# Five changes in a 15-layer hybrid network: direct fp32 down products, a reworked first attention, causal attention by four heads, zero matmuls at stage ends, counts inverted beside a projection

## The edit

Of the expert units, each third one (L0: tiles 1, 4, ...; the others: counted from the last unit, shared ones left out) multiplies the unsplit value with an unsplit copy of the down weights, as one fp32 product. In L0, ScalarE applies the relu to the value of such a unit in place.

```diff
@@ moe_setup @@
+    sb("wd_whole", shapes["wd"] if glu else [128, DIRECT_OF_L0, 128])
...
+    loads.append((t["wd_whole"][:], w["wd"] if glu else w["wd"][:, 1::3, :]))
@@ moe @@
-        def by_vector(u):
-            return not glu or u % 3 == 2
+        def direct(u):
+            b, n, tile = place(u)
+            return tile % 3 == 1 if not glu else tile >= 0 and (UNITS - 1 - u) % 3 == 0
...
-                third = (u + 1) // 3
-                if by_vector(u):
-                    pe.wait_ge(s.low_dve, third if glu else u + 1)
-                else:
-                    pe.wait_ge(s.low_pool, u + 1 - third)
+                if direct(u):
+                    if u < FUSED:
+                        pe.wait_ge(s.hid, weighed(u))
+                    else:
+                        pe.wait_ge(s.relued, relued(u))
+                    whole = t["wd_whole"][:, tile if glu else tile // 3, :]
+                    nc.tensor.matmul(out_ps[:, b % 2, :], whole, held[:, u % HELD, :], start=False,
+                                     stop=(n == NT - 1)).then_inc(s.out, 1)
+                    return
+                pe.wait_ge(s.low_pool if glu else s.low_dve, splits_before(u) + 1)
...
                 for u in highs:
-                    high_part(u)
+                    if not direct(u):
+                        high_part(u)
+                    elif u >= FUSED:
+                        act.wait_ge(s.fused, u - FUSED + 1)
+                        value = held[:, u % HELD, :]
+                        nc.scalar.activation(value, value, ACT.Relu).then_inc(s.relued, 1)
...
-                if by_vector(u):
+                if direct(u) or not glu:
                     continue
...
-                    if by_vector(u):
+                    if not glu and not direct(u):
                         low_part(u)
```

```diff
@@ program, wave_attention @@
+        wave = wave_params(nc, ctx, sub_params(a, "L0_attn_a_"))
         with nc.Block() as block:
             @block.sync
             def _(sp):
                 sp.dma_start(x[:], x_dram).then_inc(s.loaded, 16)
                 sp.dma_start(own[:], own_dram).then_inc(s.loaded, 16)
+                with nc.allow_non_contiguous_dma("parameters"):
+                    wave.issue(sp)
                 sp.wait_ge(s.loaded, 32)
...
+        def by_vector(i, n):
+            return i >= SUBS - 1 and n % 2 == 1
...
         @block.sync
         def _(sp):
-            for to, source in loads:
-                sp.dma_start(to, source).then_inc(s.loads, 16)
             for item in beside:
                 item.issue(sp)
...
+            pool.wait_ge(s.exp_in, 1)
             for g in range(2):
                 for j in range(4):
                     part = perm[:, g, 64 * g + 16 * j:64 * g + 16 * j + POS]
...
+            pool.wait_ge(s.weighted, 2 * (NB - 2))
             for item in beside:
                 item.clear(pool)
...
                 for n in range(count):
-                    take_weights(i, n)
+                    if not by_vector(i, n):
+                        take_weights(i, n)
...
+            def take_weights(i, n):
+                if n < len(stretches(i)) and by_vector(i, n):
+                    to, ps = take(dve, i, n)
+                    V.tensor_copy(to, ps).then_inc(s.moved_dve, 1)
```

```diff
+def padded_stacks(nc, ctx, name, base):
+    q, zero = base.q, base.zero
+    k = ctx.enter_context(nc.sbuf_tensor(f"{name}_k", [128, SLOTS_OF_STACK, 2, 2, SEQ], BF16))
...
+    def clear(pool):
+        pool.memset(k[:], 0.0).then_inc(s.cleared, 1)
+        pool.memset(one[:], 1.0).then_inc(s.cleared, 1)
...
+                to = k[64 * r:64 * r + 64, slot, r] if z else q[64 * r:64 * r + 64, slot]
...
+def causal_attention(nc, name, scratch, v_all, target, w, stacks, beside=(), split=()):
...
+                    mm = nc.tensor.matmul(bank(use + i)[:, 0:keys], qs[:, g, pair, q * 128:(q + 1) * 128],
+                                          ks[:, g, r, pair, kh * TB:kh * TB + keys], start=True, stop=not diagonal,
+                                          skip_group_check=True)
...
+                for r in range(2):
+                    mm = nc.tensor.matmul(s_ps[:, use % 2, r, off:TB], ks[:, g, r, pair, kt * 128:(kt + 1) * 128],
+                                          qs[:, g, pair, half * TB + off:(half + 1) * TB],
+                                          start=True, stop=True, skip_group_check=True)
+                mm.then_inc(s.sc, 1)
...
+                nc.scalar.activation(qs[MAXROW:BEYOND, G % SLOTS_OF_STACK, :, half * TB:(half + 1) * TB],
+                                     s_ps[MAXROW:BEYOND, use % 2], ACT.Copy).then_inc(s.s_read, 1)
...
+                if m < M0:
+                    dve.wait_ge(s.second, m + 1)
+                    slot, end = SECONDS - 1 - m % SECONDS, running.shape[-1] - m // SECONDS
+                    V.tensor_tensor_scan(running[:, slot, end - keys // 2:end], bank(m)[:, 0:keys // 2],
+                                         second[:, m % SECONDS, 0:keys // 2], LOWEST, ALU.max, ALU.max).then_inc(s.ring_read, 1)
+                else:
+                    dve.wait_ge(s.ring, use + 1)
+                    V.reduce_max(halves[:, q // 4, 2 * (j % 2 * 4 + q % 4) + j // 2, kh:kh + 1], ring[:, use % 3, 0:keys],
+                                 AX.X).then_inc(s.ring_read, 1)
...
+                V.tensor_copy(parts[:, :, 0], nmax[:]).then_inc(s.chain, 1)
...
+                V.tensor_tensor(parts[:, :, 2], nrest[:], parts[:, :, 1], ALU.subtract).then_inc(s.chain, 1)
@@ program @@
-                attention(nc, f"a{n}", scratch, v_all, target, w, stacks, beside, split)
+                (causal_attention if w["causal"] else attention)(nc, f"a{n}", scratch, v_all, target, w, stacks, beside,
+                                                                 split)
...
-        attend(12, xn, x, r["L3_attention"], stacks, [pre3], [pre3], [pre_l])
+        attend(12, xn, x, r["L3_attention"], padded, [pre3], [pre3],
+               [Beside(padded.issue, None, padded.landed), Beside(None, pre_l.clear, None)])
```

```diff
@@ norm @@
+            if "zero" in con:
+                if center:
+                    pe.wait_ge(s.copied, 1)
+                for _ in range(3 * no * nt - 1):
+                    nc.tensor.matmul(c_ps[:, 0, :], con["zero"][:, 0:128], con["zero"][:], start=True, stop=True)
@@ project @@
+            pe.wait_ge(s.taken, 1)
+            for _ in range(3 if add else 5):
+                nc.tensor.matmul(out_ps[:, 0, :], zero[:, 0:128], zero[:], start=True, stop=True)
@@ inverse_counts (beside a projection), pooled_mix @@
+        op.tensor_copy(inv[:], count[:]).then_inc(s.inverted, 1)
+        engine.wait_ge(s.inverted, 1)
+        op.reciprocal(inv[:], inv[:]).then_inc(s.inverted, 1)
...
-            for _ in range(84):
+            for _ in range(46):
...
-            V.tensor_copy(t1[:], count[:]).then_inc(s.setup, 1)
-            dve.wait_ge(s.setup, 1)
-            V.reciprocal(inv[:], t1[:]).then_inc(s.setup, 1)
-            dve.wait_ge(s.setup, 2)
+            dve.wait_ge(counts.s.inverted, 2)
```

More of the change, by code:

```diff
@@ L502, in wait_weighed, with relued, last_user, high_slot @@
                 engine.wait_ge(s.fused, u - FUSED + 1)
-        def by_vector(u):
-            return not glu or u % 3 == 2
+        def direct(u):
+            b, n, tile = place(u)
+            return tile % 3 == 1 if not glu else tile >= 0 and (UNITS - 1 - u) % 3 == 0
+        def relued(u):
+            return sum(direct(v) for v in range(FUSED, u + 1))
+        def last_user(k):
+            return [v for v in range(UNITS) if not direct(v)][k]
+        def high_slot(u):
+            return splits_before(u) % (EARLY + 1)
+        def splits_before(u):
+            return sum(not direct(v) for v in range(u))
         def steps_of(lead):
@@ L514, in low_of_held @@
         def low_of_held(engine, u, part):
-            whole, high = held[0:part, u % HELD, :], held_high[0:part, u % (EARLY + 1), :].bitcast(F32)
+            whole, high = held[0:part, u % HELD, :], held_high[0:part, high_slot(u), :].bitcast(F32)
             if glu:
@@ L966, in _ @@
             with nc.allow_non_contiguous_dma("rows of heads of 8"):
+                for item in constants:
+                    if item.issue:
+                        item.issue(sp)
                 stacks.empty(sp, slice(0, SLOTS_OF_STACK), s.emptied)
@@ L992, in _ @@
                 sp.wait_ge(s.stored1, stored[1])
+                for item in constants:
+                    if item.issue:
+                        item.landed(sp)
         @block.gpsimd
@@ L1690, in project @@
+def project(nc, name, src, outs, zero, split=(), also=None):
     n_out, nk = len(outs), len(src)
@@ L1846, in sb @@
             return ctx.enter_context(nc.sbuf_tensor(f"{name}_{n}", shape, dt))
-        count = sb("count", [128, SEQ], I32)
-        inv = sb("inv", [128, SEQ])
+        inv = counts.inv
         one = sb("one", [128, SEQ])
@@ L1889, in pooled_mix @@
```

(56 more changed lines are left out.)

563 lines of the change are left out of this document (519 added, 44 removed).

## What the kernel has to compute

```python
    def moe(x):                      # L0: relu; L1, L2, L3: silu(gate) * up
        hid = act(x @ W1[e] + b1[e]) * weight_of(token, e)
        return sum_over_e(hid @ W2[e] + weight_of(token, e) * b2[e])
    ...
    pooled_q = jnp.cumsum(q, axis=1) / scale          # scale = 1, 2, ..., S
    pooled_k = jnp.cumsum(pooled_q * k, axis=1) / scale
    x = x + pooled_k * v
    ...
    dots = jnp.einsum('bhid,bhjd->bhij', q, k) * scale      # 16 heads of 8
    dots = jnp.where(causal, mask_value, dots)
    attn = jax.nn.softmax(dots.astype(jnp.float32), axis=-1)
    out = jnp.einsum('bhij,bhjd->bhid', attn, v)
    return out.transpose(0, 2, 1, 3).reshape(b, n, d) @ Wo
```

## Baseline

| what | value |
|---|---|
| times of two runs | 2334.22 and 2429.33 us (median 2381.78) |
| profiled execution, its own time | 2343.6 us |
| its span, slowest core (all cores 2314.0 to 2341.9) | 2341.9 us |
| mean granted clock of that core | 0.885 |
| PE, DVE, ACT, POOL busy | 1917.7, 1609.9, 1236.9, 357.2 us |
| end of the first attention, 105 to 180 us | PE 52.66, DVE 52.15, ACT 64.92 of 75 us, clock 0.83 |
| an expert layer, 460 to 580 us | PE 109.34, DVE 94.68, ACT 59.50 of 120 us, clock 0.94 |
| causal attention, 1925 to 2100 us | PE 151.71, DVE 111.36, ACT 95.22 of 175 us, clock 0.80 |

### Profiler output for the unedited kernel

How to read it: one execution, slowest core, us unless ns; L and a number is a source line. 1 busy time by engine, 2 the same in 40 slices (tenths; PEclk the granted TensorE clock), 3 DMA queues, 4 the chain that set the end, 5 groups by cost and what they waited for, 6 DMA issues and landing times. The chain is left out here.

```text
span 2341.9 us, 30469 instructions; the slowest of 8 cores (2314.0 to 2341.9 us)
## 1 busy us (share of the span) xinstructions
PE 1917.7 (82%) x10745; PEld 948.5 (41%) x10745; DVE 1609.9 (69%) x2400; ACT 1236.9 (53%) x1697; POOL 357.2 (15%) x619
## 2 busy tenths in 40 slices
PE   2677888899888888988778787876889878889887
PEld 2453222366431224745435353451222632226545
DVE  5763889478358883965986474566886656666876
ACT  3884577654227775436424352343777435554444
POOL 2000231100000001001123130030000232222303
PEclk6687899999678998997989899998999887789998
DMA  1001500010020000112312020034000232002202
GB/s 28 1 2 58 142 15 15 1 55 18 1 82 15 15 1 24 50 31 66 92 44 73 1 73 31 0 83 73 15 15 1 64 111 53 15 1 84 63 1 78
DMA packets 101643, 93.02 MB, mean 40 GB/s; under 512 B 52468, under 2 KB 72948, under 8 KB 100980
## 3 DMA queue, kind: packets, MB, share of 16 engines
q1 hardware_dynamic: 101492, 91.08, 14.4%
HBM read 77.16 MB, written 13.43 MB: 39 GB/s over the span
## 5 line engine op out<-in xcount | busy, mean ns | idle before, releaser
L1614 DVE TENSOR_REDUCE a_halves<-a_ring 128x1 f32<-128x512 f32 (+3 forms) x904 | 543.6, 658 | 91.5 <-PE a_ring L1400 66.7
L1590 ACT ACTIVATE a_prob<-a_s_ps 128x1024 f32<-128x1024 f32 x480 | 461.2, 982 | 185.7 <-PE a_s_ps L1447 182.7
L1400 PE MATMUL a_ring<-stacks_k,stacks_q 64*128 64x512 bf16 (+3 forms) x904 | 294.8, 398 | 39.8 <-DVE a_halves L1614 38.0
L1447 PE MATMUL a_s_ps<-stacks_q,stacks_k 64*128 64x512 bf16 x960 | 287.6, 396 | 21.5 <-ACT stacks_q L1564 15.4
L1468 PE MATMUL a_o_ps<-a_prob,v 128*9 128x512 f32 (+1 forms) x1920 | 259.1, 614 | 19.5 <-ACT a_prob L1590 18.2
L649 ACT ACTIVATE m_held_high<-m_held 128x512 fp32r<-128x512 f32 (+1 forms) x251 | 157.7, 631 | 186.2 <-PE m_out_ps L563 68.9
L1400 PEld LDWEIGHTS a_ring<-stacks_k,stacks_q 64*128 64x128 bf16 x904 | 69.5, 95 | 302.8 <-DVE a_halves L1614 221.2
L814 DVE TENSOR_TENSOR m_held<-m_held,m_wide 128x512 f32<-128x512 f32 x144 | 142.9, 1020 | 32.4 <-DMA m_wide<-m_in_dram 32.2
L518 POOL TENSOR_TENSOR m_held_low<-m_held,m_held_high 128x512 fp32r<-128x512 f32 (+1 forms) x83 | 124.0, 1499 | 203.4 <-ACT m_held_high L649 202.9
L561 PE MATMUL m_out_ps<-m_held_high,L_wd_high 128*128 128x512 f32 x240 | 103.8, 433 | 38.5 <-DVE m_held_low L518 25.8
L1564 ACT ACTIVATE stacks_q<-a_s_ps 3x512 bf16<-3x512 f32 x128 | 75.3, 588 | 84.1 <-PE a_s_ps L1431 80.7
(11 more groups left out here) (595 smaller groups left out, 3585.1 us busy)
## 6 DMA issues: line engine op xcount, KB each, us to landing
m_wide<-m_in_dram SPq DMA_DIRECT2D x160, 128.0 KB, 3.1
m_wide<-m_in_dram SPq DMA_DIRECT2D x64, 256.0 KB, 3.6
s_cb<-scan_rows SPq DMA_DIRECT2D x6, 1024.0 KB, 7.2
s_cb<-scan_rows SPq DMA_DIRECT2D x10, 512.0 KB, 3.8
heads<-i_part SPq DMA_DIRECT2D x12, 384.0 KB, 3.3
heads<-i_part SPq DMA_DIRECT2D x36, 128.0 KB, 3.6
stacks_q<-heads SPq DMA_DIRECT2D x26, 128.0 KB, 2.8
stacks_k<-heads SPq DMA_DIRECT2D x26, 128.0 KB, 2.9
```

The costliest lines, as they stand in the source:

```text
L1400: mm = nc.tensor.matmul(bank_of(m)[:, 0:keys], qs[rows, g, pair, q * 128:(q + 1) * 128], ks[rows, g, pair, kh * TB:kh * TB + keys], start= ...
L1447: mm = nc.tensor.matmul(s_ps[:, use % 2, r, off:TB], ks[rows, g, pair, n * 128:(n + 1) * 128], qs[rows, g, pair, half * TB + off:(half + 1 ...
L1590: nc.scalar.activation(prob[:, slot_of[h, n], :, off:TB], s_ps[:, use % 2, :, off:TB], ACT.Exp, scale=SCALE).then_inc(s.s_read, 1)
L1614: V.reduce_max(halves[:, h % 2, kh, at:at + 1], ring[:, use % 3, 0:keys], AX.X).then_inc(s.ring_read, 1)
```

## Timing with the edit

Faster: a run takes 2.1% less time than it did.

| | before | after |
|---|---|---|
| median of the runs | 2337.15 us (10 runs) | 2290.54 us (11 runs) |
| ratio | | 0.9789, 95% interval 0.9748 to 0.9829 |
| spans of the eight cores | 2314.0 to 2341.9, mean 2328.4 us | 2262.8 to 2288.8, mean 2280.2 us |

The kernel became 2.1% faster; the interval, 1.7 to 2.5%, shows that it is faster, but whether it is by more than 2% stays open. Some executions run one die or both at a lower granted clock whatever the kernel is; ratios leave those out, and where a stage is read from fewer than eight cores the text says so.

A forecast was written before the change was run, and what follows sets the result against it. The step was taken as a serial row of stages, each term priced in its own stage, with TensorE setting the expert layers' pace; 20 + 20 + 7 + 12 + 5 = 64 us off about 2339 us gave 2275 us, range 2232 to 2318 us.

The forecast's parts named there:

- Direct products: Expert layers, TensorE setting the pace: 85 down products made direct save 0.26 us each, 22 us, counted as 20 us.
- First attention: Start of the first attention: parameter loads moved ahead and GpSimd's clearing moved to the end free about 13 us.
- sharing the moves: First attention, 105 to 180 us, ScalarE busy 64.9 of 75 us: odd stretches going to VectorE save about 7 us.
- Pooled mix: Pooled stage: inverting the counts, 6.55 us there, moves beside a projection and saves 7 us.
- Causal attention: Causal attention: half the passes, fewer and wider copies of maxima and half the chains gain 12 us of 182 us.
- the loss of packing: Causal attention: products no longer packed two to the array, a cost set against the gain; no separate size given.
- Zero matmuls at stage ends: Ends of some short stages: zero matmuls keep the clock up and save 5 us.
- The way to the other side: Strongest counter-case: unpacked causal products and clearing collisions cost time, giving 2350 us; no chance of its own given.
- 40 us of unpacked products: Counter-case, causal attention: 368 unpacked products one after another make TensorE the limit and cost 40 us.
- 15 us of collisions: Counter-case: the cleared stacks only collide with VectorE later and give back 15 us.

## Looking back

### Why the prediction was right in its time, and where its steps were not

The forecast was 2275 us (2232 to 2318), 64 us less than before; measured was a median of 2290.54 us, 46.6 us less, with a ratio of 0.9789 (0.9748 to 0.9829). The chance of 0.66 was for a gain of over 2%, and the interval does not settle that. Four stages hold nearly all of the gain: the expert layers with less work and fewer hand-overs on VectorE and ScalarE (-17.5 us, at least 11.7 of them shown to be the direct products'), the causal attention with the split of the row maxima taken from GpSimd (-14.6, 13.3 of them shown to be that split's), casts and parameter loads at the start of the first attention (-10.3, read from the traces alone), and the inverse of the counts made beside a projection (-7.8).

- **Direct products (one fp32 product in place of three fp32r ones), forecast 20 us because TensorE saves 0.26 us for each.** This step failed. It divided a row of 3.60 us by its count of 8 and took 0.45 us for one fp32 product; but each fp32 product leaves two records, so the row held four. In the kernel after, a direct product takes 0.87 us and the three that it replaces 0.71 us: TensorE loses 0.16 us each time. The layers where it sets the pace, L0, gained nothing (108.4 and 108.3 us before, 107.6 twice with all products split again, 112.0 and 108.1 us after). The layers still became 17.5 us shorter, 12.7 us of it in L2, and at least 11.7 us of it because a third of the units of L1 to L3 no longer needs a high part from ScalarE and a low part from VectorE: with every product split again, all expert layers took 588.5 us, against 576.8 us in the kernel after and 568.9 to 570.3 us in three more profiles with the same expert code, and in an L2 layer TensorE stood 8.6 us waiting for low parts from VectorE. Giving VectorE that work back, unread, while the products stayed direct, put the L2 layers at 58.5 and 58.7 us, midway between 61.4 and 61.1 without direct products and 55.3 and 55.9 with them and with the relief. So in L2 about half is VectorE's time and half the hand-over with ScalarE's part; which of the last two was not told apart. The other 5.8 of the 17.5 us stay open; two profiles of the same expert code differ by up to 8 us. That 17.5 us came out near the 20 us of the forecast is luck.
- **First attention, forecast 13 us from the start and 7 us from sharing the moves.** TensorE began to turn weights at 49.4 instead of 60.2 us, 10.8 us earlier: the mechanism was right and the size a little smaller. The three casts took 0.9 us without GpSimd's clearing beside them and 8.8 us with it; but of the 6.14 us of waiting for parameters only 3.2 us were gained, as VectorE now waits 3.23 us for GpSimd's setup. No run put the clearing back alone. The second term, VectorE taking a share of the moves from ScalarE, was nothing: from the first turn on, the stage took 128.8 us before and 129.1 after, and with ScalarE doing all the moves again it took 160.1 us in all, as with the sharing (160.3). ScalarE's busy share, 64.9 of 75 us, was not the stage's limit; TensorE still waits for turned weights from one engine or the other, 18.1 us after against 21.6 before.
- **Pooled mix, forecast 7 us.** Right: 21.0 to 13.2 us.
- **Causal attention, forecast 12 us from half the passes and their copies, less the loss of packing.** The size was near, 14.6 us, by luck: this step failed too, as the reason was another. With the old form by pairs of heads and only the split of the row maxima moved from GpSimd to VectorE, the stage took 185.3 us, against 198.6 by pairs with GpSimd's split and 184.0 by four heads: 13.3 of the 14.6 us came with all the passes and their copies (18.9 us) still there. TensorE's waits for those parts fell from 14.5 to 2.8 us, and the clock lost (time multiplied by the missing share of the clock) from 36.7 to 25.7 us; with four heads it is 15.8 us. A fuller array is not needed for these 13.3 us, and more matmuls alone do not bring them: zeros added among the old form's value products left 37.5 us of clock lost and lengthened the stage to 222.6 us. Half the passes added 1.3 us in the stage and cost 4.7 us in the norms and the attention inputs around it (37.0 against 32.3 us): with these stages the old form with VectorE's split took 217.6 us and four heads 218.1 to 221.8 us, so what the rebuilding gains beyond the split is lost around it. The whole kernel with the old form and VectorE's split took 2268.35 us in one run.
- **Zero matmuls at stage ends, forecast 5 us.** Not seen: without them the kernel stood at 0.9752 (0.9673 to 0.9831) of before, and in the stages what projections gain (111.2 instead of 114.1 us), norms lose (208.7 instead of 203.0 us; the figures without zeros are from two cores). Both together took 317 us without zeros and 314 to 320 us in six kernels with them.
- **The way to the other side, 40 us of unpacked products and 15 us of collisions.** With the forecast's other terms these add up to 2342 us and not to the 2350 us given. It did not come. The products of the maxima and the scores, which now use all 128 rows one after another, kept TensorE busy for 98.7 us, against 110.9 us by pairs at a lower clock (0.94 and 0.83), and all its work in the stage for 156.0 instead of 170.7 us, so the unpacked products cost it no time. The cleared stacks did collide with VectorE once, for about 3 us (an operation of 3.77 us beside the clearing of one stack), but the first attention kept its 10.8 us.

The time fell into the range partly by luck: two terms, 7 us for sharing and 5 us for zeros, came to nothing, and two, the direct products and the causal attention, were near in size for a wrong reason. Only the start of the first attention and the pooled mix came as they were reasoned.

### What to carry to other kernels

Before dividing a row by its count, count the operations in the code: a profile may record one product more than once. When a change takes work off several engines, ask of each which wait it ends; here the operation became dearer on the engine that looked like the limit, 0.87 instead of 0.71 us, and still paid by the work and the hand-overs that it removed elsewhere. A small serial step between engines, such as splitting eight maxima, can be worth moving to the engine that has just made its input: here its cast took 259 ns on one engine and 265 ns on the other, and its price was the wait of the next engine, 14.5 against 2.8 us. And before rebuilding a stage, try the smallest part of the rebuilding alone: here moving the split gave 13.3 of 14.6 us, without the cost in the stages around.

### What was not expected of the hardware

- A direct fp32 product of 128x512 takes 0.87 us in two records, an fp32r one 0.235 us.
- A cast of 33 elements on VectorE took 8.21 us beside GpSimd's clearing and 0.18 us without it; it ended at 31.73 us, when the last of the clearings on end had ended (31.68 us).
- In the causal attention by pairs, TensorE's waits of up to 4.0 us for the parts of the maxima, 14.5 us together, went with 11.0 us of lost clock (36.7 us, and 25.7 us when 11.7 us of that wait were gone); adding 24.2 us of matmuls elsewhere in the same stage gave none of it back (37.5 us).
